# Folding a batch normalisation and a residual sum into the centring product of the layer normalisation behind it

### What does this kernel compute?

```python
y = y.transpose(0, 2, 1).reshape(b, ci, h, w)
wy = _conv1x1(y, W_w, W_b)
mean = wy.mean(axis=(0, 2, 3), keepdims=True)
var = wy.var(axis=(0, 2, 3), keepdims=True)
wy = (wy - mean) * jax.lax.rsqrt(var + 1e-05)
wy = wy * bn_gamma[None, :, None, None] + bn_beta[None, :, None, None]
return wy + x

def _layernorm(x, axis=-1, eps=1e-05):
    m = jnp.mean(x, axis=axis, keepdims=True)
    v = jnp.var(x, axis=axis, keepdims=True)
    return (x - m) / jnp.sqrt(v + eps)
```

### What does the change do?

The barrier at the end of the stage moves ahead of the aggregation. Before it, TensorE multiplies `centre` with the columns of `X`, written in row order into two banks that stay open. VectorE makes `centre_s`, which is `centre` with its rows scaled by the batch normalisation's scale; TensorE adds `centre_s` times `WY` to the open banks, and a column of `centre` times the shift. Its copy `cshift` enters as bias of ScalarE's square and of VectorE's copy. `XO` is made by GpSimd alone, in the first normalisation. 20 idle products become 6.

```diff
--- before.py
+++ after.py
@@ -209,6 +209,8 @@
         bstd = sb("bstd", [P, 1], where=sB)
         bscale = sb("bscale", [P, 1], where=sB)
         bshift = sb("bshift", [P, 1], where=sB)
+        cshift = sb("cshift", [P, 1], where=sB)
+        centre_s = sb("centre_s", [P, P], where=sB)
         sB.close()
         sX.close()
 
@@ -388,8 +390,8 @@
             "f_mm", "f_max", "f_exp", "rsum1_ready", "p1_norm", "t1_mm"))
         d_piece = [sem(f"d_piece{b}") for b in range(B)]
         p1_out = [sem("p1_out0"), sem("p1_out1")]
-        wy_mm, wy_out, bmv_ready, bstd_ready, bn_ready, bn_out = (sem(n) for n in (
-            "wy_mm", "wy_out", "bmv_ready", "bstd_ready", "bn_ready", "bn_out"))
+        wy_mm, wy_out, bmv_ready, bstd_ready, bn_ready, shift_mm = (sem(n) for n in (
+            "wy_mm", "wy_out", "bmv_ready", "bstd_ready", "bn_ready", "shift_mm"))
 
 
         mean_mm, sq_done, var_mm, std_done, xn_done, xh_done = (sem(n) for n in (
@@ -819,7 +821,11 @@
                         weighted(u - 1)
                     if u < NT:
                         transposes(u)
-                idle(20, 0)
+                pe.wait_ge(centre_ready, 1)
+                pe.wait_ge(f_exp, 4 * NT)
+                for i, x in enumerate(BOTH):
+                    pe.matmul(ps[:, i, :].rearrange("p (i y x) -> p i y x", y=BS, x=P // BS), centre[:],
+                              X[:, x].rearrange("p (i x y) -> p i y x", y=BS, x=P // BS), start=True, stop=False)
                 end_stage(pe, k)
 
             def norm(c, k, src, cols, rms=False, moe=None):
@@ -828,12 +834,23 @@
                 tiles = TT // P
                 spare = 4 if rms else 6
                 one = len(cols) == 1
-                if c == 0:
-                    pe.wait_ge(centre_ready, 1)
                 if moe:
                     wait_loaded(pe, MOE1 if moe is moe1 else MOE2)
-                for i, x in enumerate(cols):
-                    pe.matmul(ps[:, i, :], centre[:], src[:, x], start=True, stop=True).then_inc(mean_mm, 1)
+                if c == 0:
+                    idle(6, spare)
+                    pe.wait_ge(centre_ready, 2)
+                    for i in range(2):
+                        for part in range(2):
+                            mm = pe.matmul(ps[:, i, part * 2 * P:(part + 1) * 2 * P].rearrange("p (a y x) -> p a y x", y=BS, x=P // BS),
+                                           centre_s[:], WY[:, 0, part, i, :].rearrange("p (a x y) -> p a y x", y=BS, x=P // BS),
+                                           start=False, stop=(part == 1))
+                            if i == 0 and part == 0:
+                                pe.wait_ge(bn_ready, 1)
+                                pe.matmul(ps[:, 4, 0:1], centre[:], bshift[:], start=True, stop=True).then_inc(shift_mm, 1)
+                        mm.then_inc(mean_mm, 1)
+                else:
+                    for i, x in enumerate(cols):
+                        pe.matmul(ps[:, i, :], centre[:], src[:, x], start=True, stop=True).then_inc(mean_mm, 1)
                 for i in range(len(cols)):
                     idle(3 if one else 1 - i, spare)
                     pe.wait_ge(sq_done, base + i + 1)
@@ -1397,22 +1414,17 @@
                         ins = stats(n - 2)
 
                 link(ins)
+                end_stage(dve, k)
                 dve.bn_aggr(bmv[:], bst[:].rearrange("p t s -> p (t s)")).then_inc(bmv_ready, 1)
                 dve.wait_ge(bstd_ready, 1)
                 link(dve.reciprocal(bscale[:], bstd[:]))
                 link(dve.tensor_tensor(bscale[:], bscale[:], bng[:, 0:1], ALU.mult))
+                dve.tensor_scalar(centre_s[:], centre[:], bscale[:], None, ALU.mult).then_inc(centre_ready, 1)
                 link(dve.tensor_tensor(bshift[:], bmv[:, 0:1], bscale[:], ALU.mult))
                 dve.tensor_tensor(bshift[:], bng[:, 1:2], bshift[:], ALU.subtract).then_inc(bn_ready, 1)
 
-                for i in range(NB):
-                    dve.wait_ge(bn_out, i * P // TT + 1)
-                    x = slice(i * P, (i + 1) * P)
-                    hf, part, at = i // 4, i // 2 % 2, slice(i % 2 * P, (i % 2 + 1) * P)
-                    blocks = "p (j x y) -> p j x y"
-                    dve.tensor_tensor(XO[:, x].rearrange("p (y j x) -> p j x y", y=BS, x=BS),
-                                            X[:, x].rearrange(blocks, y=BS, x=BS),
-                                            WY[:, 0, part, hf, at].rearrange(blocks, y=BS, x=BS), ALU.add)
-                end_stage(dve, k)
+                dve.wait_ge(shift_mm, 1)
+                dve.tensor_copy(cshift[:], ps[:, 4, 0:1]).then_inc(bn_ready, 1)
 
             def norm(c, k, src, cols, dst, rms=False, moe=None):
                 base, back, done = NORM_TILES[c], NORM_BACK[c], NORM_OUT[c]
@@ -1420,7 +1432,10 @@
                     wait_loaded(dve, MAMBA)
                 for i in range(len(cols)):
                     dve.wait_ge(sq_done, base + i + 1)
-                    dve.tensor_copy(dev[:, i, :], ps[:, i, :])
+                    if c == 0:
+                        dve.tensor_scalar(dev[:, i, :], ps[:, i, :], cshift[:], None, ALU.add)
+                    else:
+                        dve.tensor_copy(dev[:, i, :], ps[:, i, :])
                 if rms:
                     for i in range(len(cols)):
                         dve.wait_ge(rms_std, i + 1)
@@ -1885,19 +1900,19 @@
                         copy_probT(n)
                     if n in (1, 2, 3, 4):
                         high_taps(n - 1)
+                end_stage(act, k)
                 act.wait_ge(bmv_ready, 1)
                 act.activation(bstd[:], bmv[:, 1:2], ACT.Sqrt, bias=eps5[:]).then_inc(bstd_ready, 1)
-                act.wait_ge(bn_ready, 1)
-                for hf in range(2):
-                    wy = WY[:, 0, :, hf, :]
-                    act.activation(wy, wy, ACT.Identity, bias=bshift[:], scale=bscale[:]).then_inc(bn_out, 1)
-                end_stage(act, k)
 
             def norm(c, k, src, cols, rms=False, moe=None):
                 base, done = NORM_TILES[c], NORM_OUT[c]
                 for i in range(len(cols)):
                     act.wait_ge(mean_mm, base + i + 1)
-                    act.activation(sq[:, i, :], ps[:, i, :], ACT.Square).then_inc(sq_done, 1)
+                    if c == 0:
+                        act.wait_ge(bn_ready, 2)
+                        act.activation(sq[:, i, :], ps[:, i, :], ACT.Square, bias=cshift[:]).then_inc(sq_done, 1)
+                    else:
+                        act.activation(sq[:, i, :], ps[:, i, :], ACT.Square).then_inc(sq_done, 1)
                 for i in range(len(cols)):
                     act.wait_ge(var_mm, base + i + 1)
                     var = ps[:, 2 + i, 0:TT // P]
@@ -2186,6 +2201,16 @@
 
             def norm(k):
 
+                pool.wait_ge(bn_ready, 1)
+                for hf in range(2):
+                    for part in range(2):
+                        at = hf * TT + part * 2 * P
+                        ins = pool.tensor_scalar(XO[:, at:at + 2 * P].rearrange("p (a y x) -> p a x y", y=BS, x=P // BS),
+                                                 WY[:, 0, part, hf, :].rearrange("p (a x y) -> p a x y", y=BS, x=P // BS),
+                                                 bscale[:], bshift[:], ALU.mult, ALU.add)
+                link(ins)
+                whole = XO[:].rearrange("p (i y x) -> p i x y", y=BS, x=P // BS)
+                pool.tensor_tensor(whole, whole, X[:, 0:N].rearrange("p (i x y) -> p i x y", y=BS, x=P // BS), ALU.add)
                 end_stage(pool, k)
 
             def stage3(k):
```

### What did one profiled run look like?

One profiled execution on the slowest core, in us unless ns is written; L12 is line 12 of the kernel. 1 busy time (PEld: TensorE's weight loads), 2 busy tenths in 40 slices (PEclk: granted clock), 3 DMA queues, 4 the chain that ended last, 5 costly groups with the idle time before them and its releaser, 6 DMA issues.

```text
span 575.8 us, 11567 instructions; the slowest of 8 cores (568.0 to 575.8 us)
## 1 busy us (share of the span) xinstructions
PE 529.6 (92%) x4462; PEld 408.6 (71%) x4462; DVE 375.1 (65%) x703; ACT 346.1 (60%) x681; POOL 209.3 (36%) x226
## 2 busy tenths in 40 slices
PE   3899999999976988899999999999999999898997
PEld 2677887778653545688889889997655598576585
DVE  3676656656636445766778666674657589717985
ACT  4365655565544864677766556656466474327785
POOL 3344445354315452122233222225120339005933
PEclk9879999999999999999999999999989999959999
DMA  8931222122200000000000000020350000000300
GB/s 223 288 99 53 59 58 67 48 72 60 65 6 5 1 1 1 0 1 2 2 0 2 2 1 1 3 73 1 107 208 0 1 1 1 2 0 8 140 1 19
DMA packets 12286, 24.23 MB, mean 42 GB/s; under 512 B 4304, under 2 KB 5928, under 8 KB 11848
## 3 DMA queue, kind: packets, MB, share of 16 engines
q1 hardware_dynamic: 12232, 23.49, 13.8%
HBM read 22.95 MB, written 0.28 MB: 40 GB/s over the span
## 4 chain that ended last, share of the span: by engine, by line
PE 73%; DVE 12%; ACT 5%; issue 4%; POOL 2%; DMA 1%; PEldq 1%; PEld 1%; SPq 1%; DVEq 0%; ACTq 0%; POOLq 0%
PE ps L314 11%; PE ps L315 10%; PE ps L316 10%; PE ps L917 6%; PE ps L687 5%; PE ps L664 5%; DVE moe_hl L310 4%; PE ps L699 3%; PE ps L675 2%; PE ps L633 1%; PE ps L836 1%; PE ps L847 1%; PE ps L799 1%; DMA wmaskf<-in_wmask 1%; POOL prob L2155 1%
## 5 line engine op out<-in xcount | busy, mean ns | idle before, releaser
L2195 POOL TENSOR_SCALAR prob<-prob,rsum 128x128 f32<-128x128 f32 (+3 forms) x64 | 47.8, 747 | 128.3 <-DVE rsum L1476 128.3
L310 DVE TENSOR_TENSOR pTl<-ps,pTh 128x512 fp32r<-128x512 f32 (+2 forms) x96 | 50.3, 552 | 46.2 <-ACT pTh L1965 45.9
L1804 ACT ACTIVATE uT<-ps,gshift,grstd 128x1024 f32<-128x1024 f32 x32 | 38.5, 1203 | 41.5 <-PE ps L687 41.5
L2133 POOL TENSOR_TENSOR prob<-prob,sum 128x512 f32<-128x512 f32 x32 | 34.3, 1072 | 79.7 <-DVE sum L1326 79.7
L1965 ACT ACTIVATE pTh<-ps 128x512 fp32r<-128x512 f32 (+2 forms) x96 | 43.7, 490 | 24.8 <-PE ps L917 24.5
L1956 ACT ACTIVATE prob<-ps,nmax 128x128 f32<-128x128 f32 (+3 forms) x64 | 47.6, 744 | 8.3 <-DVE nmax L1470 8.2
L310 DVE TENSOR_TENSOR moe_hl<-moe_h,moe_hh 128x512 fp32r<-128x512 f32 x48 | 47.8, 1022 | 7.1 <-ACT moe_hh L2037 5.3
L1317 DVE TENSOR_REDUCE max<-ps 128x8 f32<-128x512 f32 x32 | 22.0, 688 | 46.5 <-PE ps L664 46.4
L1470 DVE TENSOR_REDUCE nmax<-ps 128x1 f32<-128x128 f32 (+3 forms) x64 | 48.0, 749 | 0.2 <-PE ps L907 0.2
L917 PE MATMUL ps<-ident,prob 128*128 128x128 f32 x288 | 43.2, 277 | 0.9 <-POOL prob L2195 0.8
L664 PEld LDWEIGHTS ps<-k,qm 64*64 64x64 f32 x1024 | 33.9, 140 | 11.5 <-issue 11.5
(11 more groups left out here) (336 smaller groups left out, 1378.8 us busy)
## 6 DMA issues: line engine op xcount, KB each, us to landing
xwin<-in_xwin SPq DMA_DIRECT2D x32, 256.0 KB, 2.7
moe_w<-in_moe_w SPq DMA_DIRECT2D x2, 2048.0 KB, 12.8
X<-in_x SPq DMA_DIRECT2D x4, 512.0 KB, 8.4
moe_cb<-rows SPq DMA_DIRECT2D x4, 512.0 KB, 6.5
wqkvT<-in_wqkv SPq DMA_DIRECT2D x1, 1536.0 KB, 12.5
moe_w<-in_moe_w SPq DMA_DIRECT2D x2, 512.0 KB
taps<-in_taps SPq DMA_DIRECT2D x1, 928.0 KB
wmaskf<-in_wmask SPq DMA_DIRECT2D x1, 768.0 KB
```

The costliest lines, as they stand in the source:

```text
L310: return eng.tensor_tensor(dst, whole, high.bitcast(F32), ALU.subtract)
L1804: act.activation(uT[:, n % 2, :, :, :].rearrange("p h s q -> p s h q"), ps[:, 4:6, :].rearrange("p u (m h q) -> p (u m) h q", h=H0, q=QB), ...
L2195: pool.tensor_scalar(pr, pr, rsum2[:, s % 4:s % 4 + 1], 1.0, ALU.mult, ALU.mult).then_inc(nm_done, 1)
```

### How fast was the old version?

| | us |
|---|---|
| median of 3 runs | 577.54 |
| time of the profiled execution | 577.61 |
| span of its slowest core | 575.8 |
| spans of the 8 cores | 568.0 to 575.8 |
| TensorE busy | 529.6 (92% of the span) |
| VectorE busy | 375.1 (65%) |
| ScalarE busy | 346.1 (60%) |
| GpSimd busy | 209.3 (36%) |

### What happened to the run time?

About level: a run takes 0.3% more time than it did.

The changed kernel takes 578.42 us (median of 11 runs, 575.42 to 579.20), the kernel before beside it 576.29 us (11 runs). The ratio is 1.003, with a 95% interval of 1.0015 to 1.0044: about 1.7 us slower, where 1.6 us faster was forecast. The ratios in this document come from the fast runs alone and are not the quotient of the two medians.

A forecast was written before the change was run, and what follows sets the result against it. The serial chain from batch statistics to first normalisation was taken as paid in full: 2.8 us saved after the scale, less 1.3 us lost before it, 1.5 us net; 575.9 us expected, 573.9 to 577.9 in 8 of 10 cases.

The forecast's parts named there:

- the forecast's sum: Seam from batch statistics to first normalisation: 2.8 us saved less 1.3 us lost, net gain 1.5 us; 2.3 if load stays early.
- the seam is a serial chain: From ready batch statistics to the first normalisation, nothing that matters runs in parallel; TensorE's row at 218.00 us is filler.
- its length is paid in full by the kernel: Every microsecond between ready batch statistics and the first normalisation was claimed to count fully in the kernel's time.
- the products with X, which the barrier waits for, take 2 us: Ahead of the aggregation: TensorE runs them from 218.0 to 220.0 us, so aggregation starts about 220.2 instead of 219.65, 0.55 lost.
- the half of the products with `WY` ahead of the first square costs 0.99 us: Between scale and first square: two of four 256-column products, half of 1.98 us; whole stretch about 1.7 instead of 4.51, saving 2.8.
- the barrier and the table load lose 1.3 us together: Ahead of the square root: aggregation 0.55 us later, load probably behind the barrier; square root at 221.5 instead of 220.2 us.
- GpSimd stays out of the way: Residual sum in first normalisation: at most 5.7 us from 223, ending near 229; if 2.5 times slower, kernel about 582 us.

### Why was the prediction wrong?

The main cause of the outcome (about 1.7 us slower, where 1.6 us faster was forecast): in the changed kernel TensorE reads `X` and `WY` with a step of 16 bytes between columns, which halves the rate of fp32 products. It was tested by moving the permutation from the read to the write side and changing nothing else: the products with X fell from 3.76 to 1.88 us, and the seam between the last copy to `WY` and the attention's first product from 16.35 to 12.61 us. The kernel before has 13.82 us there. So the step costs 3.74 us of the seam: about 1.88 ahead of the aggregation of the statistics, 0.90 ahead of the first square, 0.95 behind it. The rest of the change gains 1.21 us, where the forecast's sum had 1.5. With all steps taken out of TensorE's operands (VectorE restores the order, for 0.4 us) the seam is 13.01 us and the kernel level with the one before (ratio 0.9996, 0.9977 to 1.0014), where the changed kernel is at 1.003 (1.0015 to 1.0044). The other way round, the step put alone into the centring products of the kernel before made them 3.85 us instead of 1.98 and that kernel about 1.4 us slower (ratio 1.0024, 1.0000 to 1.0047).

- **That the seam is a serial chain, and that its length is paid in full by the kernel: the first held, the second is not borne out.** The changes of its parts add up to that of the seam. The seam grew by 2.53 us on an undisturbed core, and the kernel by about 1.7 us (0.9 to 2.5). With no step in TensorE's operands and the table load ahead of the barrier the seam was 1.57 us shorter than before and the kernel the same (ratio 1.0001, 0.9986 to 1.0016: 0.8 us less to 0.9 more). So even the forecast's 1.5 us in the seam might not have shown in the kernel's time.
- **That the products with X, which the barrier waits for, take 2 us: wrong, by a factor of nearly two. This is the step that failed first.** They took 3.76 us. The forecast took their time from products of the same shape that read consecutive addresses. The aggregation therefore started 2.17 us later, relative to the last copy, where 0.55 was forecast; without the step it starts 0.29 us later.
- **That the half of the products with `WY` ahead of the first square costs 0.99 us: wrong, for the same reason.** The first square started 2.67 us after the scale, where 1.7 was forecast; without the step it starts 1.77 us after it. The saving of this part was 1.84 us, not 2.8. The second square came 1.81 us behind the first instead of 0.79, a cost of 1.0 us which the forecast did not count at all.
- **That the barrier and the table load lose 1.3 us together: near in size without the step, in part by luck.** Without the step the square root starts 2.79 us after the last copy, where it starts 1.31 us after it in the kernel before: 1.48 us. Two errors offset each other in it: the barrier cost 0.29 us instead of 0.55, and the load 1.19 instead of 0.75, as it waited for the aggregation too and not only for the barrier. In the kernel before it started at 218.91 us, ahead of the aggregation (219.65); in the changed kernel it starts 0.08 us after the aggregation's end. Two waits now stand between the last copy and the square root, where there was one; that this is the reason was not tested. In both kernels the square root's row stands right behind the load's. The Trainium skill, page ScalarE: Activation LUTs, section "Step-by-step: what each stage is for", says that a load is placed right before the activation that needs it; this agrees.
- **That GpSimd stays out of the way: held.** Its five instructions took 5.7 us, from 222.60 to 228.38, and the attention begins at 232.82 us. The same five took as long in the variant with the permutation on the write side, whose seam is 12.61 us.
- **Another explanation, that the barrier and the load carry the loss, fell.** Both are in the variant with the permutation on the write side, and its seam is 1.21 us shorter than that of the kernel before. They are a real term of 1.5 us, smaller than the 2.74 us that the change saves between scale and first square when there is no step.
- **A cost that nobody forecast:** on two of the eight cores the clock fell to its lower level within the seam, which made it 16.89 and 20.30 us. Neither was the slowest core in that execution, so the fall did not set its time. What follows the seam took 336.6 us on the core with 20.30 us, and 339.4 to 343.4 us on the others.

### What carries over to other kernels?

A permutation written into the address of a moving operand is not free because the instruction count stays the same: look at the byte distance of neighbouring columns. With fp32 a distance of 16 bytes doubled the time of the product, 8 bytes did not; the same permutation in the address of the written bank cost nothing. And work put ahead of a barrier "because the engine is idle" is on the chain as soon as it lasts longer than what the others wait for: take its time from a row with the same addresses. And a seam shorter by 1 us need not make the kernel shorter by 1 us: here 1.57 us less in the seam left it level.

### What did the runs show of the hardware?

- fp32 products of 512 columns: two took 1.98 us from consecutive addresses, 2.06 us with a step of 8 bytes, 3.85 us with 16 bytes, the step being in the read and in the written address; 3.76 us with 16 bytes in the read address alone, beside 1.88 us in the same place without. The Trainium skill, page SBUF — State Buffer, in its paragraph on cachelines (section "Door 1: The DMA port swizzle"), says that at least two reads must fall in each 16-byte line for full bandwidth. These rows agree.
- The same paragraph says that any access out of sequence in PSUM slows matmuls significantly. The measurement decides otherwise for the writes of these products: with 128 bytes from one written column to the next the pair took 1.88 us, as with consecutive addresses, and with 8 bytes in both addresses 2.06.
- The clock fell in this seam only where the products read with a step of 16 bytes. Between 224 and 235 us the granted clock was below 1.00 on 2 of 8 cores of the changed kernel, on 7 of 8 with the table load ahead of the barrier, and on 8 of 8 in the kernel before with the step alone, one profiled execution each. Between 210 and 235 us it was 1.00 on all 40 cores of the five kernels whose products read without a step or with 8 bytes. The kernel before with 16 and with 8 bytes differs in nothing but the step. On core 2 of the changed kernel the clock was 0.50, the lower level of 1.2 GHz, from 224 to 234 us, and its seam 20.30 us instead of 16.35. The products with the step were shown busy without a break (2.00 of 2.00 us on the slowest core of the changed kernel, from 215.6 us on), so full busy time does not show that the clock will hold. Why the clock falls is open.
- A shorter chain did not help against this: with the table load ahead of the barrier the gap ahead of the products with `WY` is shorter, yet more cores fell (7 instead of 2, one execution each), and that kernel was the slowest of all (ratio 1.0099, 1.0073 to 1.0125).
- What follows the seam took 336.5 to 345.1 us on single cores, over all kernels. The longest had the lowest clock in late stages: 0.51 from 510 to 525 us on the core with 345.1 us, 1.00 there on one with 336.5 us of the same execution. The three cores with a seam of 19.67 us or more all had 336.6 us behind it, near the least, and none was its kernel's slowest. A gain of 1 us in the seam did not show against that in the time of the slowest core; it did in the seam itself, which repeats within 0.02 us from core to core as long as the clock holds.
